# Rows of a batch placed five loads behind instead of three, and the next layer norm's scale sent along as a column

## The chip, the core and the metric

One NeuronCore of a Trainium2 chip runs the whole kernel. The metric is the device time of one execution in microseconds; less is better. The engines are TensorE (PE, with its weight loads as PEld), VectorE (DVE), ScalarE (ACT), GpSimd (POOL) and SyncE (SP), which issues most of the DMAs and does no arithmetic.

## The reference, cut to what matters

The input x is 16 batches of 256 tokens by 256 features. Everything is float32.

```
x = layernorm(x + attn(x))                 # linear attention, elu+1 features, 16 heads
x = layernorm(x + xattn(x, ctx, ctx))      # cross attention, one head, 77 context rows a batch
x = layernorm(x + ffn(x))

def layernorm(x):  m = mean(x); v = var(x);  return (x - m) / sqrt(v + 1e-5)

def ffn(hidden):                           # hidden [S=16, B=256, 256]
    ln1 = layernorm(hidden) * ln1_weight + ln1_bias
    h   = hidden + proj(causal_attention_over_S(qkv(ln1)))     # 16 heads, 4 key/value heads
    x   = layernorm(h) * ln2_weight + ln2_bias
    top2 of softmax(x @ router); 8 experts, each  gelu(x @ w1) @ w2
    return h + sum of the two experts' outputs times their gates
```

The output of the second layer norm goes straight into another layer norm (ln1), whose rows already have a mean of about zero and the variance v / (v + 1e-5), v being the variance that the second one measured.

## The kernel before

The program has five parts in a row: constants, `context_keys`, `two_attentions`, `batch_axis_attention` and `experts`. Each engine has its own program, in a fixed order, and they meet through semaphores.

`two_attentions` does the first two lines of the reference, one batch a turn, as a software pipeline. In turn n the engines work on different batches, each in the order of its own `step`:

- PE: keys times values of batch n, query projection of n+1, outputs of n-2, numerators of n (`L708`), the transpose of x1 of n-1 (`turn_x1`, `L735`), first half of keys and values of n+1, scores of n-1, the transpose of the attention of n (`turn_att`, `L717`), second half, `project_v` of n-1 (`L762`, it raises `v_mm`), output projection of n, transpose of the probabilities.
- DVE: `sum_1` of n-1 (`L600`), diagonal, `normalise_1` of n-1 (`L629`, it needs POOL's `rstd`), `q_combine` of n+1 (`L550`), `divide` of n, and then `sum_2` and the moments of n-2.
- ACT: two copies of n-2, then `normalise_and_store` of n-3 (`L513`), which writes the finished rows into `x2`, and then `q_features`, the copies and the exponentials.
- POOL: `root` of the first layer norm of n-1 (`L424`, `L426`), x1 plus a bias (`L440`), then, once `x_tok` of n+1 has landed, the bias onto it (`L444`), `x_low` of n+2 (`L431`), `root` of the second layer norm of n-2, and `scaled_mean` and `shift` of it (`L452`, `L454`).

`x2` has two buffers, taken by turns, so batch k+2 is written where batch k was. `normalise_and_store(k)` therefore waits until the DMAs that took batch k-2 away have landed:

```
wait(act, x2_out[k.par], k.turn * T * 16)
```

SP's queue is one list, written out by hand. `load(n)` issues, in this order, the x_t of batch n+2 (after POOL's `x_low` of n), x_tok of n (after DVE's `sum_1` of n-2, `L392`), ctx of n (after PE's `project_v` of n-2, `L395`), and a sixteenth of the expert weights (two DMAs of 256 KB, `L383` and `L385`). `place_rows(k)` (`L404`) waits for `x2_ready` of batch k and moves it with two DMAs of 128 rows into `resid`, each into four partitions of 32 rows. The queue before is `load(n)`, `place_rows(n-3)`, `load(n+1)`, and so on.

`batch_axis_attention` does the attention over the batch axis and the router, in eight groups of 512 tokens. DVE takes `first_statistics` of `resid` (`L1091`, `L1094`), POOL turns them into `rstd_x` and `shift_x` (`L942` to `L946`), and ACT's `first_rows` (`L977`) applies them. DVE's `add` (`L1167`) of a group waits for PE's projection (`L1345`) and for POOL's `residual` of the group before. `experts` runs 71 tiles of 128 tokens and then the last layer norm; the change touches only how it addresses `resid`.

Of the kernel before, what the change touches and what calls it, by code (L numbers as in the profile page):

```python
# [282 lines left out]
def two_attentions(nc, mem_all, dram, const, kept, keep):  # L283


    with ExitStack() as stack:
# [32 lines left out]
        x2 = [m.sb(f"x2_{i}", [P, T, D]) for i in range(2)]  # L319
# [5 lines left out]
        scaled_mean, shift = m.sb("scaled_mean", [P, T]), m.sb("shift", [P, T])  # L325
        rstd = [m.sb(f"rstd{i}", [P, T]) for i in range(2)]
# [17 lines left out]
         prob_t_ready, xv_ready, x2_ready, mean_scaled, shift_ready, dve_step) = (m.sem(n) for n in (  # L344
             "ones_set", "q_mm", "kv_mm", "sum_mm", "num_mm", "out_mm", "q_exp", "kv_act", "att_mm", "q_ready", "k_ready",
             "diag_ready", "att_ready", "att_high", "att_split", "x_high", "x_split", "bias_added", "x1_ready", "x1_bv_ready", "x1_t_mm", "s_mm", "p_t_mm", "v_mm",
             "o_mm", "x1_t_ready", "sc_ready", "exp_done", "prob_t_ready", "xv_ready", "x2_ready", "mean_scaled", "shift_ready", "dve_step"))
# [17 lines left out]
        with nc.Block() as block:  # L365

            @block.sync
            def _(sp):
                def load_x_t(k):
                    wait(sp, x_split, k.n - 1)  # L370
                    sp.dma_start(x_t[k.par][:, :, :], dram["x_t"][:, :, bass.ds(k.n * N, N)]).then_inc(x_t_in[k.par], 16)

                def load_later_weights():
                    for name in ("ln1_w", "ln1_b", "ln2_w", "ln2_b"):
                        sp.dma_start(keep[name][:, :], dram[name]).then_inc(keep["weights_in"], 16)
                    for name in ("w_qkv2", "w_router"):
                        sp.dma_start(keep[name][:, :, :], dram[name]).then_inc(keep["weights_in"], 16)
                    for half in range(2):
                        sp.dma_start(keep["w_proj"][half * P // 2:(half + 1) * P // 2, :, :], dram["w_proj"])\
                          .then_inc(keep["weights_in"], 16)  # L380

                def load_experts(k):
                    sp.dma_start(keep["w1"][:, k.n:k.n + 1, :], dram["moe_w1_rows"][:, k.n:k.n + 1, :])\  # L383
                      .then_inc(keep["experts_in"], 16)
                    sp.dma_start(keep["w2"][:, 2 * k.n:2 * k.n + 2, :], dram["moe_w2_rows"][:, 2 * k.n:2 * k.n + 2, :])\  # L385
                      .then_inc(keep["experts_in"], 16)

                def load(k):
                    if k.off(2).there:
                        load_x_t(k.off(2))  # L390
                    wait(sp, s_ready[0], k.n - 1)
                    sp.dma_start(x_tok[k.par][:, :, :], dram["x_rows"][:, bass.ds(k.n * T, T), :])\  # L392
                      .then_inc(x_tok_in[k.par], 16)
                    wait(sp, v_mm, k.n - 1)
                    sp.dma_start(ctx_b[k.par][:, :, :], dram["ctx_t"][:, :, bass.ds(k.n * CTX, CTX)])\  # L395
                      .then_inc(ctx_in[k.par], 16)
                    load_experts(k)

                def place_rows(k):

                    sp.wait_ge(x2_ready, k.n + 1)
                    for t in range(T):
                        eighths = slice(t * P // T + k.n, (t + 1) * P // T, B)
                        sp.dma_start(resid[eighths, :, :], x2[k.par][:, t, :]).then_inc(x2_out[k.par], 16)  # L404

                load(Batch(0, 0))
                load(Batch(0, 1))
                load_later_weights()
                for n in range(2, B + 3):
                    if n < B:  # L410
                        load(Batch(n // 2, n % 2))
                    if n >= 3:
                        place_rows(Batch((n - 3) // 2, (n - 3) % 2))

            @block.gpsimd
            def _(pool):
# [17 lines left out]
                def step(k):  # L434
# [25 lines left out]
            def _(act):  # L460
# [48 lines left out]
                def normalise_and_store(k):  # L509
                    wait(act, x2_out[k.par], k.turn * T * 16)  # L510
                    act.wait_ge(shift_ready, k.n + 1)
                    for t in range(T):
                        ins = nc.scalar.activation(x2[k.par][:, t, :], s[1][:, t, :], ACT.Identity,  # L513
                                                   bias=shift[:, t:t + 1], scale=rstd[1][:, t:t + 1])
# [339 lines left out]
def batch_axis_attention(nc, mem_all, dram, const, keep):  # L854
# [4 lines left out]
    with ExitStack() as stack:  # L859
# [4 lines left out]
        stats_x, stats_h = m.sb("stats_x", [P, NI, 6]), m.sb("stats_h", [P, NI, 6])  # L864
        mv_x, mv_h = m.sb("mv_x", [P, NI, 2]), m.sb("mv_h", [P, NI, 2])
        var, mean = m.sb("var", [P, NI]), m.sb("mean", [P, NI])
        rstd_x, rstd_h = m.sb("rstd_x", [P, NI]), m.sb("rstd_h", [P, NI])
        shift_x, shift_h = m.sb("shift_x", [P, NI]), m.sb("shift_h", [P, NI])
# [27 lines left out]
        resid = keep["resid"]  # L896
# [12 lines left out]
        names = ("pool_const x_var h_var x_rstd h_rstd xh1_ready k_ready v_turned shift_done exp_done prob_ready "  # L909
# [4 lines left out]
        with nc.Block() as block:  # L914

            @block.gpsimd
            def _(pool):
# [21 lines left out]
                def root(which, g, mv, rstd, shift):  # L939

                    wait_apart(pool, s[f"{which}_var"], g + 1)
                    steps.chain(nc.gpsimd.tensor_scalar(var[:, :], mv[:, :, 1], EPS, None, ALU.add))  # L942
                    wait(pool, s["xh1_ready" if which == "x" else "xh2_ready"], g)
                    steps.chain(nc.gpsimd.tensor_tensor(rstd[:, :], var[:, :], const["minus_half"][:, :], ALU.pow))
                    steps.chain(nc.gpsimd.tensor_tensor(mean[:, :], mv[:, :, 0], rstd[:, :], ALU.mult))
                    nc.gpsimd.tensor_scalar(shift[:, :], mean[:, :], -1.0, None, ALU.mult).then_inc(s[f"{which}_rstd"], 1)  # L946
# [5 lines left out]
                def residual(g):  # L952
                    pool.wait_ge(s["h_ready"], 2 * g + 2)
                    for i in range(2):
                        rows = resid[:, g * NI + 2 * i:g * NI + 2 * i + 2, :]
                        nc.gpsimd.tensor_tensor(rows, rows, h_rows[:, 2 * i:2 * i + 2, :], ALU.add).then_inc(s["keep_done"], 1)

                for n in range(-2, GROUPS + 2):
                    if there(n + 2):
                        root("x", n + 2, mv_x, rstd_x, shift_x)  # L960
                    if there(n - 3) and n < GROUPS:
                        scatter(n - 3, range(0, 3))
                    if there(n - 1):
                        root("h", n - 1, mv_h, rstd_h, shift_h)
# [6 lines left out]
            def _(act):  # L971
                act.wait_ge(keep["weights_in"], 128)

                def normalise(g, which, rows, out, rstd, shift, ready):
                    act.wait_ge(s[f"{which}_rstd"], g + 1)
                    for u in range(NI):
                        ins = nc.scalar.activation(out[:, u, 0:D], rows(u), ACT.Identity, bias=shift[:, u:u + 1],  # L977
                                                   scale=rstd[:, u:u + 1])
                    ins.then_inc(ready, 1)

                def first_rows(g):
# [4 lines left out]
                    normalise(g, "x", lambda u: resid[:, g * NI + u, :], xh1, rstd_x, shift_x, s["xh1_ready"])  # L986

                def second_rows(g):
# [5 lines left out]
                    normalise(g, "h", lambda u: h_rows[:, u, :], xh2[g % SENDS], rstd_h, shift_h, s["xh2_ready"])  # L994
# [91 lines left out]
            def _(dve):  # L1086
                steps = Steps(dve, s["dve_step"])

                def statistics(rows, stats, mv, ready):
                    for u in range(NI):  # L1090
                        last = steps.mark(nc.vector.bn_stats(stats[:, u, :], rows(u)))  # L1091
                    steps.need_apart(last)
                    for u in range(NI):
                        ins = nc.vector.bn_aggr(mv[:, u, :], stats[:, u, :])  # L1094
                        if u < NI - 1:
                            steps.mark(ins)
                    ins.then_inc(ready, 1)

                def first_statistics(g):
                    wait(dve, s["x_rstd"], g)  # L1100
                    statistics(lambda u: resid[:, g * NI + u, :], stats_x, mv_x, s["x_var"])

                def second_statistics(g):
                    wait(dve, s["h_rstd"], g)
                    steps.need(added[g])
                    statistics(lambda u: h_rows[:, u, :], stats_h, mv_h, s["h_var"])
# [53 lines left out]
                def add(g, i):  # L1160
# [5 lines left out]
                    x = resid[:, g * NI:(g + 1) * NI, :].rearrange("p (y i) d -> p y i d", i=2)[:, :, i, :]  # L1166
# [54 lines left out]
                for par in range(2):  # L1221
                    dve.wait_ge(keep["x2_out"][par], B // 2 * T * 16)
                for n in range(-3, GROUPS + 2):
# [12 lines left out]
                    if there(n + 3):  # L1236
                        first_statistics(n + 3)
# [156 lines left out]
def experts(nc, mem_all, dram, const, keep):  # L1394

    with ExitStack() as stack:
# [78 lines left out]
        def end_vector(dve, steps):  # L1475
# [9 lines left out]
            for j, (first, wide) in enumerate(TURNS):  # L1485
# [4 lines left out]
                steps.chain(V.tensor_tensor(rows, rows, keep["resid"][:, first:first + wide, :], ALU.add))  # L1490
# [379 lines left out]
def decoder_kernel(nc, dram):  # L1870
    with ExitStack() as stack:
# [15 lines left out]
        keep = {"resid": m.sb("resid", [P, TILES, D]), "x2_out": [m.sem(f"x2_out{i}") for i in range(2)],  # L1887
# [85 lines left out]
```

## Time and profile before

| | us |
|---|---|
| median of 3 runs (842.98 to 848.88) | 844.51 |
| the profiled execution: its time | 846.86 |
| its span, first to last instruction | 844.8 |
| busy in the span: PE, PEld | 639.8, 543.7 |
| busy in the span: DVE, ACT, POOL | 569.7, 392.6, 305.9 |
| issue to landing, median on the page: `x_tok` (256 KB) | 7.2 |
| the same: a load of expert weights (256 KB) | 3.1 |
| the same: a load of `xm` (130.5 KB, rows of 1044 bytes) | 2.1 |

The profiled execution took 846.86 us, of which 2.1 us lie outside the span. All times of rows are us from the start of the span. `two_attentions` runs from about 36 to 286, `batch_axis_attention` from there to about 500, and `experts` from there to the end. Idle time of an engine matters only where the chain of work passes through it, so the busy shares alone say little here.

### The profile page before, as it was taken

The numbers are of one execution on the slowest core, as the hardware profiler recorded it, in microseconds if no ns is written. First come the engines' busy times: TensorE is split into PE (matmuls) and PEld (weight loads), VectorE is DVE, ScalarE is ACT, GpSimd is POOL, SyncE is SP. The second block draws the span as 40 slices with busy tenths as digits, with TensorE's granted clock in tenths as the row PEclk, the third lists the DMA queues.
The fourth block names the chain that finished last, engine by engine and source line by source line (L and its number), as shares of the span: only waits on it lengthen the run. The fifth ranks groups of instructions, "written<-read, shape, count | busy, mean of one in ns | idle before, by whom it ended". The sixth has DMA issues, their size and how long they took to land. (4 is left out here: it accounts for less than half of the span.)

```text
span 844.8 us, 19043 instructions
## 1 busy us (share of the span) xinstructions
PE 639.8 (76%) x5128; PEld 543.7 (64%) x5137; DVE 569.7 (67%) x1917; ACT 392.6 (46%) x922; POOL 305.9 (36%) x407
## 2 busy tenths in 40 slices
PE   4889878888886188988986502999999999999000
PEld 3669767677774066766765401888888888888000
DVE  1257777777675266788886359777777777776672
ACT  1335534445443255665543235555555555554132
POOL 0025343443443201366666652222222222222341
PEclk9889999999997599999996655999999999999555
DMA  5142434334331100011111123122222222221674
GB/s 184 35 142 84 101 98 96 102 87 110 78 95 26 25 1 3 2 40 53 53 53 64 52 102 126 58 75 75 75 75 75 75 75 75 75 73 50 229 245 131
DMA packets 48604, 69.17 MB, mean 82 GB/s; under 512 B 10576, under 2 KB 35280, under 8 KB 48560
## 3 DMA queue, kind: packets, MB, share of 16 engines
q1 hardware_dynamic: 40144, 46.29, 19.7%
q0 software_dynamic: 6480, 17.87, 5.7%
q10 hardware_dynamic: 1936, 4.46, 1.8%
q8 instruction: 24, 0.39, 0.2%
q14 instruction: 20, 0.16, 0.1%
HBM read 40.21 MB, written 24.19 MB: 76 GB/s over the span
## 5 line engine op out<-in xcount | busy, mean ns | idle before, releaser
L1569 POOL DMA_INDIRECT results<-all_w_qkv,ex_home x71 | 67.8, 955 | 203.9 <-DVE all_w_qkv L1709 198.6
L1608 ACT ACTIVATE ex_hid_hi<-ex_p_t 128x256 fp32r<-128x256 f32 x142 | 46.9, 382 | 77.9 <-PE ex_p_t L1765 77.9
L144 PE MATMUL ex_p_y<-ex_w_hi,ex_hid_hi 128*128 x284 | 81.6, 287 | 1.1 <-DVE ex_hid_lo L1701 1.1
L849 POOL DMA_INDIRECT dispatched<-all_xh,all_slot_u x64 | 68.1, 1064 | 35.6 <-issue 16.6
L145 PE MATMUL ex_p_y<-all_w,ex_hid_hi 128*128 x284 | 80.3, 283 | 0.0
L146 PE MATMUL ex_p_y<-ex_w_hi,ex_hid_lo 128*128 x284 | 79.7, 281 | 0.0
L1709 DVE TENSOR_SCALAR all_w_qkv<-ex_p_y,ex_gate 128x256 f32<-128x256 f32 x71 | 34.4, 484 | 50.8 <-PE ex_p_y L146 50.8
L144 PE MATMUL ex_p_h<-ex_w_hi,ex_x_hi 128*128 x142 | 63.1, 444 | 0.5 <-DVE ex_x_lo L1694 0.5
L144 PEld LDWEIGHTS ex_p_y<-ex_w_hi,ex_hid_hi 128*128 128x128 f32 x284 | 53.6, 189 | 13.3 <-issue 10.2
L1595 ACT ACTIVATE ex_xm_t<-ex_p_x,all_ln_b,all_ln_w 128x128 f32<-128x128 f32 x142 | 57.6, 466 | 7.5 <-PE ex_p_x L1746 7.5
L1602 ACT ACTIVATE all_w_proj<-ex_p_h 128x512 f32<-128x512 f32 x71 | 42.5, 598 | 39.0 <-PE ex_p_h L146 39.0
L146 PE MATMUL ex_p_h<-ex_w_hi,ex_x_lo 128*128 x142 | 56.8, 400 | 0.0
L145 PE MATMUL ex_p_h<-all_w,ex_x_hi 128*128 x142 | 56.7, 399 | 0.0
L1701 DVE TENSOR_TENSOR ex_hid_lo<-ex_p_t,ex_hid_hi 128x256 fp32r<-128x256 f32 x142 | 53.6, 419 | 1.5 <-ACT ex_hid_hi L1608 0.3
L145 PEld LDWEIGHTS ex_p_y<-all_w,ex_hid_hi 128*128 128x128 f32 x284 | 53.7, 189 | 0.2
L146 PEld LDWEIGHTS ex_p_y<-ex_w_hi,ex_hid_lo 128*128 128x128 f32 x284 | 53.8, 190 | 0.0
L444 POOL TENSOR_TENSOR at_x_tok<-at_x_tok,shared_b_out 128x512 f32<-128x512 f32 x16 | 21.1, 1320 | 89.7 <-DMA at_x_tok<-in_x_dram 89.7
L1746 PE MATMUL ex_p_x<-all_identity,ex_xm 128*128 128x128 f32 x142 | 27.9, 279 | 28.3 <-DMA ex_xm<-dispatched 27.3
L1765 PE MATMUL ex_p_t<-all_identity,all_w_proj 128*128 128x128 f32 x284 | 46.0, 285 | 0.8 <-ACT all_w_proj L1602 0.7
L1269 PE MATMUL ba_bank<-ba_xn_t,all_w_qkv 128*64 128x256 f32 x384 | 45.5, 395 | 1.0 <-ACT ba_xn_t L999 1.0
L513 ACT ACTIVATE at_x<-at_s,at_shift,at_rstd 128x256 f32<-128x256 f32 x32 | 17.5, 593 | 48.6 <-POOL at_shift L454 48.5
L1269 PEld LDWEIGHTS ba_bank<-ba_xn_t,all_w_qkv 128*64 128x64 f32 x384 | 28.3, 142 | 15.3 <-issue 1.6
(244 smaller groups left out, 1852.4 us busy)
## 6 DMA issues: line engine op xcount, KB each, us to landing
ex_xm<-dispatched SPq DMA_DIRECT2D x71, 130.5 KB, 2.1
all_w<-in_moe_w_dram SPq DMA_DIRECT2D x32, 256.0 KB, 3.1
all_w<-results SPq DMA_DIRECT2D x12, 512.0 KB, 7.0
shared_x_t<-in_x_t_dram SPq DMA_DIRECT2D x16, 256.0 KB, 7.1
at_x_tok<-in_x_dram SPq DMA_DIRECT2D x16, 256.0 KB, 7.2
all_resid<-at_x SPq DMA_DIRECT2D x32, 128.0 KB
out_dram<-all_w ACTq DMA_DIRECT2D x6, 512.0 KB
dispatched<-all_tail SPq DMA_DIRECT2D x8, 261.0 KB
```

What stands on the lines that cost most here:

```text
L144: nc.tensor.matmul(out, a_hi, b_hi, start=(start and i == 0), stop=False)
L145: nc.tensor.matmul(out, a_hi, b_lo, start=False, stop=False)
L146: ins = nc.tensor.matmul(out, a_lo, b_hi, start=False, stop=(stop and i == len(pairs) - 1))
L849: nc.gpsimd.indirect_dma_start(out=dram["dispatched"], out_offset=bass.IndirectOffsetOnAxis(ap=keep["slot_u"][g % SENDS][:, u, k:k + 1], a ...
L1269: ins = nc.tensor.matmul(out[HALF * i:HALF * (i + 1), :], w_qkv[:, c, which * HALF:(which + 1) * HALF], tiles[:, :, i, :], start=(c == 0), ...
L1569: nc.gpsimd.indirect_dma_start(out=dram["results"], out_offset=bass.IndirectOffsetOnAxis(ap=home[par][:, 0:1], axis=0), in_=ym[par], in_of ...
L1595: ins = nc.scalar.activation(xm_t[par][:, c, :], p_x[:, c, :], ACT.Identity, bias=keep["ln2_b"][:, c:c + 1], scale=keep["ln2_w"][:, c:c + 1])
L1602: nc.scalar.activation(hid[par], p_h[par][:, :], ACT.Gelu_apprx_tanh).then_inc(s["hid_ready"], 1)
L1608: nc.scalar.activation(hid_hi[par][:, cs, :], p_t[half], ACT.Copy).then_inc(s["hid_high"], 1)
L1701: V.tensor_tensor(hid_lo[par][:, cs, :], p_t[half], hid_hi[par][:, cs, :].bitcast(F32), ALU.subtract).then_inc(s["hid_split"], 1)
L1709: V.tensor_scalar(ym[par], p_y[par][:, 0:D], gate[par][:, 0:1], None, ALU.mult)\
L1765: ins = nc.tensor.transpose(p_t[half][:, c, :], hid[par][:, cols], const["identity"][:, :])
```

## The change

In `two_attentions` the placing of batch k stands in SP's queue behind `load(k+5)` and no longer behind `load(k+3)`. `x2` and `resid` get a 257th column. POOL works out, from the second layer norm's own variance and `rstd`, what the first layer norm of the next part would measure (`v * rstd * rstd`), adds eps, takes the power -0.5, and writes it into that column of `x2` with four more instructions. The last of them waits, like ACT's rows, until the buffer's earlier batch has been placed. `place_rows` waits for both. In `batch_axis_attention` DVE's `first_statistics` and POOL's `root("x", ...)` are gone, and ACT's `first_rows` multiplies by the column and adds nothing.

```
             # two_attentions
-        x2 = [m.sb(f"x2_{i}", [P, T, D]) for i in range(2)]
+        x2 = [m.sb(f"x2_{i}", [P, T, D + 1]) for i in range(2)]
...
                 def place_rows(k):
                     sp.wait_ge(x2_ready, k.n + 1)
+                    sp.wait_ge(x2_scale_ready, k.n + 1)
...
-                for n in range(2, B + 3):
+                BEHIND = 5
+                for n in range(2, B + BEHIND):
                     if n < B:
                         load(Batch(n // 2, n % 2))
-                    if n >= 3:
-                        place_rows(Batch((n - 3) // 2, (n - 3) % 2))
+                    if n >= BEHIND:
+                        place_rows(Batch((n - BEHIND) // 2, (n - BEHIND) % 2))
...
             # POOL, at the end of its step, batch old = n - 2
                         nc.gpsimd.tensor_tensor(scaled_mean, mv[1][:, :, 0], rstd[1], ALU.mult)...
+                        nc.gpsimd.tensor_tensor(own_var[:, :], mv[1][:, :, 1], rstd[1][:, :], ALU.mult).then_inc(own_var_step, 1)
                         wait_apart(pool, mean_scaled, old.n + 1)
                         nc.gpsimd.tensor_scalar(shift[:, :], scaled_mean[:, :], -1.0, None, ALU.mult).then_inc(shift_ready, 1)
+                        done = old.n * 3
+                        pool.wait_ge(own_var_step, done + 1)
+                        nc.gpsimd.tensor_tensor(own_var[:, :], own_var[:, :], rstd[1][:, :], ALU.mult).then_inc(own_var_step, 1)
+                        wait_apart(pool, own_var_step, done + 2)
+                        nc.gpsimd.tensor_scalar(own_var[:, :], own_var[:, :], EPS, None, ALU.add).then_inc(own_var_step, 1)
+                        pool.wait_ge(own_var_step, done + 3)
+                        wait(pool, x2_out[old.par], old.turn * T * 16)
+                        nc.gpsimd.tensor_tensor(x2[old.par][:, :, D], own_var[:, :], const["minus_half"][:, 0:T], ALU.pow)\
+                          .then_inc(x2_scale_ready, 1)
...
             # batch_axis_attention
-                    if there(n + 2):
-                        root("x", n + 2, mv_x, rstd_x, shift_x)
...
-                    normalise(g, "x", lambda u: resid[:, g * NI + u, :], xh1, rstd_x, shift_x, s["xh1_ready"])
+                    for u in range(NI):
+                        rows = resid[:, g * NI + u, :]
+                        ins = nc.scalar.activation(xh1[:, u, :], rows[:, 0:D], ACT.Identity, scale=rows[:, D:D + 1])
+                    ins.then_inc(s["xh1_ready"], 1)
...
-                    if there(n + 3):
-                        first_statistics(n + 3)
...
-        keep = {"resid": m.sb("resid", [P, TILES, D]), ...
+        keep = {"resid": m.sb("resid", [P, TILES, D + 1]), ...
```

## Rows read from the trace of the kernel before

**Rows 1.** Waits of the engines, 60 to 250: us in total, times, longest.

```profile
POOL at_x_tok L444 <- DMA at_x_tok<-in_x_dram: 74.4, 11, 7.2
DVE at_x L629 <- POOL at_rstd L426: 31.5, 14, 3.0
```

**Rows 2.** Timeline of DVE: start, duration; two turns' first instruction.

```profile
81.08 0.69 DVE L600 TENSOR_TENSOR at_s<-at_p_out_att,at_x_tok 128x512 f32<-128x512 f32 x1 [0.33 <-PE at_p_out_att L146]
92.14 0.69 DVE L600 TENSOR_TENSOR at_s<-at_p_out_att,at_x_tok 128x512 f32<-128x512 f32 x1 [0.30 <-PE at_p_out_att L146]
```

**Rows 3.** Timeline of SP's queue: start and duration of DMA issues.

```profile
90.74 0.59 SPq L395 DMA_DIRECT2D at_ctx_b<-in_ctx_t_dram  x1
...
134.34 0.59 SPq L395 DMA_DIRECT2D at_ctx_b<-in_ctx_t_dram  x1
...
135.61 0.43 SPq L385 DMA_DIRECT2D all_w<-in_moe_w_dram  x1
141.82 1.22 SPq L404 DMA_DIRECT2D all_resid<-at_x  x2
...
143.74 0.60 SPq L392 DMA_DIRECT2D at_x_tok<-in_x_dram  x1
149.50 0.58 SPq L395 DMA_DIRECT2D at_ctx_b<-in_ctx_t_dram  x1
...
254.79 25.66 SPq L404 DMA_DIRECT2D all_resid<-at_x  x8
```

**Rows 4.** Timeline of all engines, one turn in the middle.

```profile
136.41 1.26 POOL L444 TENSOR_TENSOR at_x_tok<-at_x_tok,shared_b_out 128x512 f32<-128x512 f32 x1 [7.08 <-DMA at_x_tok<-in_x_dram]
...
139.23 0.71 POOL L426 TENSOR_TENSOR at_rstd<-at_var,all_minus_half 128x2 f32<-128x2 f32 x1
...
140.02 0.20 POOL L452 TENSOR_TENSOR at_scaled_mean<-at_mv,at_rstd 128x2 f32<-128x2 f32 x1
...
140.69 0.22 POOL L424 TENSOR_SCALAR at_var<-at_mv 128x2 f32<-128x2 f32 x1
140.71 1.09 ACT L513 ACTIVATE at_x<-at_s,at_shift,at_rstd 128x256 f32<-128x256 f32 x2 [4.08 <-POOL at_shift L454]
...
141.90 0.73 DVE L629 TENSOR_SCALAR at_x<-at_s,at_mv,at_rstd 128x256 f32<-128x256 f32 x2 [2.79 <-POOL at_rstd L426]
...
143.95 0.60 PE L735 MATMUL at_p_sum_x<-all_identity,at_x 128*128 128x128 f32 x4
...
146.63 0.60 PE L717 MATMUL at_p_out_att<-all_identity,at_att 128*128 128x128 f32 x4
```

**Rows 5.** Line L404, the placing: duration min/median/max ns, first and last start us.

```profile
L404 SPq DMA_DIRECT2D all_resid<-at_x x32: 520/577/686, 83.2 to 279.9; - x32
```

**Rows 6.** Half-microsecond windows: us, engines' busy us, then PEclk, DMA share, GB/s.

```profile
139.50:140.00 0.50, 0.50 (x4) 0.50 (x4) 0.00 (x0) 0.00 (x0) 0.44 (x1) 0.50 0.00 0
...
143.00:143.50 0.50, 0.50 (x6) 0.48 (x5) 0.50 (x1) 0.00 (x0) 0.50 (x1) 1.00 0.21 29
...
259.50:260.00 0.50, 0.20 (x1) 0.20 (x2) 0.50 (x3) 0.20 (x2) 0.00 (x0) 1.00 0.27 49
...
260.50:261.00 0.50, 0.50 (x7) 0.50 (x6) 0.25 (x2) 0.00 (x0) 0.08 (x1) 1.00 0.00 0
```

**Rows 7.** Timeline of PE, DVE and ACT, from the last project_v to the next part.

```profile
258.23 1.03 PE L762 MATMUL at_p_num_v<-shared_w_v,at_ctx_b 128*77 128x256 f32 x4
...
285.97 1.41 DVE L1091 BATCH_NORM_STATS2 ba_stats_x<-all_resid 128x6 f32<-128x256 f32 x4 [9.66 <-DMA all_resid<-at_x]
...
290.10 2.07 ACT L977 ACTIVATE ba_xh<-all_resid,ba_shift_x,ba_rstd_x 128x256 f32<-128x256 f32 x4 [10.77 <-POOL ba_shift_x L946]
```

**Rows 8.** Timeline of PE and DVE in batch_axis_attention, around the add of group 3.

```profile
375.00 3.73 PE L1345 MATMUL ba_bank<-all_w_proj,ba_o_t 64*128 64x256 f32 x32 [0.75 <-ACT ba_o_t L1051]
...
378.52 1.39 DVE L1091 BATCH_NORM_STATS2 ba_stats_x<-all_resid 128x6 f32<-128x256 f32 x4
...
380.31 0.66 DVE L1167 TENSOR_TENSOR ba_h_rows<-ba_bank,all_resid 128x512 f32<-128x512 f32 x1
```

More of the change, by code:

```diff
@@ L895, in batch_axis_attention @@
             keep[n] for n in ("xh2", "slot_u", "count", "experts", "segments", "one_e", "tile_no", "tail"))
-        resid = keep["resid"]
+        resid, x2_out = keep["resid"], keep["x2_out"]
         def there(g):
@@ L937, in _, with root @@
                 steps = Steps(pool, s["pool_step"])
[L939 to L946, printed above, removed]
+                def root(g):
+                    wait_apart(pool, s["h_var"], g + 1)
+                    steps.chain(nc.gpsimd.tensor_scalar(var[:, :], mv_h[:, :, 1], EPS, None, ALU.add))
+                    wait(pool, s["xh2_ready"], g)
+                    steps.chain(nc.gpsimd.tensor_tensor(rstd_h[:, :], var[:, :], const["minus_half"][:, :], ALU.pow))
+                    steps.chain(nc.gpsimd.tensor_tensor(mean[:, :], mv_h[:, :, 0], rstd_h[:, :], ALU.mult))
+                    nc.gpsimd.tensor_scalar(shift_h[:, :], mean[:, :], -1.0, None, ALU.mult).then_inc(s["h_rstd"], 1)
                 def scatter(g, tiles):
@@ L963, in _ @@
                     if there(n - 1):
-                        root("h", n - 1, mv_h, rstd_h, shift_h)
+                        root(n - 1)
                         residual(n - 1)
@@ L972, in _ @@
                 act.wait_ge(keep["weights_in"], 128)
[L974 to L979, printed above, removed]
+                for par in range(2):
+                    act.wait_ge(x2_out[par], B // 2 * T * 16)
                 def first_rows(g):
@@ L993, in second_rows @@
                             bank_of.wait_full(act, "h", g - SENDS, c)
-                    normalise(g, "h", lambda u: h_rows[:, u, :], xh2[g % SENDS], rstd_h, shift_h, s["xh2_ready"])
+                    act.wait_ge(s["h_rstd"], g + 1)
+                    for u in range(NI):
+                        ins = nc.scalar.activation(xh2[g % SENDS][:, u, 0:D], h_rows[:, u, :], ACT.Identity,
+                                                   bias=shift_h[:, u:u + 1], scale=rstd_h[:, u:u + 1])
+                    ins.then_inc(s["xh2_ready"], 1)
                 def turned(g, what, out, scale, bias, ready):
@@ L1087, in _ @@
                 steps = Steps(dve, s["dve_step"])
[L1089 to L1101, printed above, removed]
                 def second_statistics(g):
@@ L1221, in _ @@
                 for par in range(2):
-                    dve.wait_ge(keep["x2_out"][par], B // 2 * T * 16)
-                for n in range(-3, GROUPS + 2):
+                    dve.wait_ge(x2_out[par], B // 2 * T * 16)
+                for n in range(-1, GROUPS + 2):
                     if there(n):
@@ L1489, in end_vector @@
                 steps.chain(V.tensor_tensor(rows, rows, more, ALU.add))
-                steps.chain(V.tensor_tensor(rows, rows, keep["resid"][:, first:first + wide, :], ALU.add))
+                steps.chain(V.tensor_tensor(rows, rows, keep["resid"][:, first:first + wide, 0:D], ALU.add))
                 wait(dve, shift_ready, j - 1)
@@ L1886, in decoder_kernel @@
         const = constants(nc, m, dram)
-        keep = {"resid": m.sb("resid", [P, TILES, D]), "x2_out": [m.sem(f"x2_out{i}") for i in range(2)],
+        keep = {"resid": m.sb("resid", [P, TILES, D + 1]), "x2_out": [m.sem(f"x2_out{i}") for i in range(2)],
                 "w1": m.sb("w1", [P, E * C, F]), "w2": m.sb("w2", [P, E * K4, D]), "experts_in": m.sem("experts_in"),
```

23 lines of the change are left out of this document (11 added, 12 removed).

## The prediction

> **What bounds the kernel now.** I read the views in this order: the page's 40 slices (where are the parts, and who is busy in each), the waits of the attention part (who waits for whom), the start of one instruction a turn (how long is a turn), and the timelines of one turn and of SP's queue (what closes the circle). The change touches only `two_attentions` and `batch_axis_attention`, so the part from about 500 on is left as it is.
>
> In the attention part the longest wait is POOL's for `x_tok`, 74.4 us in 11 turns, and behind it DVE waits 31.5 us for POOL's `rstd` [rows 1]. The turn from 81.08 to 92.14 took 11.06 us [rows 2]. It already had every kind of instruction in it, but no placing ahead of its loads. The turn from 134.34 to 149.50, measured at SP's issue of ctx, took 15.2, and it is one of the longer ones [rows 3]. I name the moment of that issue C(n); it follows `project_v` in PE's turn n. C(3) is 90.74, C(6) 134.34, C(7) 149.50 [rows 3]. C(15) has no load, so I take the end of its `project_v`, 258.23 + 1.03 = 259.3 [rows 7]. Twelve turns in 168.5 us are 14.0 a turn.
>
> The circle that makes it so: ACT writes x2 at 140.71, SP places it at 141.82 and only then issues `x_tok` at 143.74; an `x_tok` lands some 7 us later (7.2 by the median; the one issued a turn before freed POOL at 136.41 after 7.08 us of idle), and POOL then adds the bias, splits x and does both roots, until ACT may write the next x2 and DVE may normalise at 141.90 [rows 3, 4]. So 1.1 + 1.9 + 7.2 + 4.3 = 14.5 us. The placing in front of the loads is what holds a turn.
>
> **The moved placing: what it takes away.** Behind `load(n+5)` it no longer makes a load wait for x2. Alone this would give a free turn back, and C(4) comes at 90.74 + 11.06 = 101.8, since the first placing now stands behind C(4).
>
> **What it puts in the place of that.** This decides the sum. `place_rows(k)` stands behind `load(k+5)`, and that holds the wait for `project_v` of batch k+3, thus C(k+4). But x2 has two buffers: ACT writes batch k+2 in its turn k+5, as the third thing of the turn, and POOL writes its column as the last thing of its turn k+4. Both wait until batch k has been placed. Behind POOL's wait stands the `root` of the first norm for turn k+5, and for it waits DVE's `normalise_1`, and behind that in DVE's order `divide`; PE waits for x1 and for `divide`, and `project_v` of this turn comes after both. That gives C(k+5), and so a new circle with one placing in each turn. I sum it from C(n) to C(n+1).
>
> 1. From C to the second placing DMA's issue. ctx, w1 and w2 come first; w2 is issued at 135.61 and takes 0.43, so it ends 1.70 after C (134.34) [rows 3], and the first placing DMA takes 0.6: 2.3 us.
> 2. From that issue to landing. The last placing was issued at 279.9 [rows 5], and DVE, which waits for it, began at 285.97 [rows 7]: 6.1 us. Its place is now behind 512 KB of expert weights: 0 to 1.5 more, and I take 0.7, as traffic of the weights and the start of the placing overlap by about that. Bound below: the pair first issued at 254.79 [rows 3] has its last traffic before 260.5 [rows 6], 5.7 after the first issue; were the landing seen at once, C to landing is 1.7 + 5.7 = 7.4. Above it is 8.4 + 1.5 = 9.9. I take 9.1, nearest to the one placing whose waiter the trace shows.
> 3. From landing to x1. POOL's power and the gap behind it, 140.02 - 139.23 = 0.79; from the next root's first instruction to DVE's start, 141.90 - 140.69 = 1.21; DVE 0.73 [rows 4]. Together 2.7 us. (ACT's way is as long or shorter: 1.09 for x2 [rows 4], then two passes of the queries.)
> 4. From x1 to the next C. PE from `turn_x1` at 143.95 to 149.50 is 5.55 when it is held by nothing [rows 3, 4]. But `turn_att` needs `divide`: x1 was ready at 142.63, and `turn_att` started at 146.63 [rows 4], of which about 0.5 was PE's own queue; 3.5 + (149.50 - 146.63 = 2.87) = 6.3. Then the clock: PE stood idle for two microseconds before 139, and the granted clock was 0.50 at 139.5, at 1.2 GHz, and 1.00 again at 143.0 [rows 6]. In the new turn PE has finished its early work at about C + 6 and x1 comes at C + 12, so a longer idle stands right in front of this stretch; some 3.5 us of it at half clock cost up to 1.2 more. 6.3 to 7.5; I take 7.1.
>
> The new turn is 9.1 + 2.7 + 7.1 = 18.9 us, with bounds 7.4 + 2.7 + 6.3 = 16.4 and 9.9 + 2.7 + 7.5 = 20.1. The placings of batches 0 to 10 stand behind loads, so 11 turns go at this pace, C(4) to C(15): 101.8 + 11 x 18.9 = 309.7 instead of 259.3, **+50.4 us**. Later placings have no load in front and are early enough; the drain after C(15) stays as it is.
>
> The placings' traffic: before, the DMA share of a lone pair is 0.27 of 16 engines [rows 6], so about four engines carry it, with the 4 destination partitions of each DMA. The Trainium skill (DMA: Bandwidth & Descriptors, "Why a DMA increments its semaphore by 16 and not by 1") says that the number of engines is the largest number up to 16 that divides both sides' slowest dimension, 4 here; by that the slow landing stays in the changed kernel, and the trace agrees with its 0.27.
>
> **POOL's four new instructions.** Two products and an addition, each about like the 0.20 of the scaled mean, and a power of 0.71 [rows 4]: 1.3 us, some 1.7 with their waits. In the circle all but the power lie ahead of the landing, while POOL waits; that power is in the sum. If the circle did not exist, POOL has slack in a free turn. In the last batch they are not covered: the column is ready about 0.8 us after ACT's rows, and the last placing waits. +0.8, bounds 0.3 and 1.7. The 257th column in DVE's, ACT's and POOL's reads of `resid` changes no element count: 0.
>
> **The next part.** DVE's first statistics at 285.97 and POOL's root behind them end at ACT's start at 290.10 [rows 7]. ACT now starts when the rows have landed: -4.1. In the loop DVE loses 380.31 - 378.52 = 1.8 us of work in each of five turns, but `add`, which follows, mostly waits anyway: in groups 0 and 1 for PE and POOL, in 2 for POOL's `residual`. In group 3 it could start at the end of PE's projection, 375.00 + 3.73 = 378.73 [rows 8], which leaves 1.3 to 1.5; in group 4 PE ends as DVE does. I take -1.3, bounds 0 and -4.
>
> **Sum.** +50.4 + 0.8 - 4.1 - 1.3 = +45.8 us on the profiled execution of 846.86, which lies 2.4 above the median. From the median, 844.5 + 45.8 = **890 us**. With the short circle of 16.4 C(15) is 282.2: +22.9 - 4.6 = +18, 863. With 20.1 it is 322.9: +63.6 - 4.6 = +59, 904.
>
> **The rivals.**
>
> *The free loop (faster).* The placing lands in time, and nothing takes the place of the old wait. Twelve turns of 11.06 are 132.7 instead of 168.5, -35.8, and with the rest -40.4: 804 us. ACT wants the buffer about 0.9 us after DVE's turn begins, which is about C + 2.3. So it decides for itself at a landing within 2.3 us of C, and its issue alone ends there. For it: nothing waited for `x2_out` in the loop before. Against: there the placing of batch k stood in turn k+3, with two turns to land in. Chance 0.08.
>
> *The short landing.* The circle is there, but a placing lands like a weight load of the pair's size, 3.1 us after its issue by the median on the profile's page, thus C to landing is 2.3 + 3.1 = 5.4. The turn is 5.4 + 2.7 + 7.1 = 15.2, C(15) 269.0: +9.7 - 4.6, 850 us. Against it stand the four engines and the 6.1 us. Chance 0.05.
>
> *Dear rows.* A placed row is 1028 bytes and no longer begins at multiples of 1024. At worst each goes as two pieces and the traffic of a pair, at most the 5.7 us above, doubles; at best nothing changes, as the 1044-byte rows of `xm` suggest, which land in a median of 2.1 us. Near that end I take 1.0 us a pair, and the turn grows by it: 45.8 + 11.0, 901 us. Chance 0.12. The Trainium skill (DMA: Bandwidth & Descriptors, "How a descriptor splits into AXI transactions") says that a piece which doesn't start at a multiple of 256 bytes begins its reading below its start, so that 1028 bytes would take five transactions and not four; that estimate, a quarter more on 5.7 us, is 1.4 a turn, 906 us. No row of before has a placing of this kind.
>
> *No change in the loop.* SP's loads turn out to wait for something else for as long, and only the next part gains: 840 us. Chance 0.02.
>
> **How the numbers follow.** The forecast has 0.73, and dear rows 0.12. The range of 8 in 10 takes in both, with the bounds of the landing and of the clock: 863 to 912, the upper end being 904 with the price of dear rows on most turns. A measurement of this kernel can tell about 1% from no change, 8.4 us. Faster by more: the free loop, 0.08. Within 1%: the part of the short landing that comes out below 853, and the last rival, 0.05. Slower: 0.87.
>
> **What would show it.** A turn of DVE's `L600` in the middle should be 16.4 to 20 us. POOL should stand before its new power, and ACT before x2 (`L513`), for some 6 us a turn, both until a placing has landed; the wait for `x_tok` should be nearly gone, and DVE should wait for POOL's `rstd` 5 us or more. The first free turns should last until C(4). In the next part ACT should begin as soon as the last rows are there. I am wrong in the main if ACT and POOL don't wait for `all_resid<-at_x`, and in the size if that landing is not about 9 us after ctx, or if PE's clock does not fall in the gap.

## The result, and the profile after

Four runs of the changed kernel took 902.99 us by the median (899.66 to 906.95), four of the kernel before 843.94 (842.98 to 848.88): a ratio of 1.070, interval 1.064 to 1.076. The profiled execution took 906.95, span 904.0, granted clock 0.852 over the span (before 0.883). The forecast was 890 us in a range from 863 to 912. In this text C(n) is again the moment of SP's issue of ctx in turn n, a turn is the time from one such issue to the next, and a placing is the pair of DMAs that moves one batch's rows from `x2` into `resid`.

First the waits of the engines in the changed kernel, 60 to 250 us (us in total, times, longest), to stand beside [rows 1]:

```profile
DVE at_x L643 <- POOL at_rstd L429: 59.8, 10, 8.6
ACT at_x L527 <- DMA all_resid<-at_x: 55.9, 7, 8.3
POOL at_x L467 <- DMA all_resid<-at_x: 51.5, 7, 7.7
PE at_p_sum_x L749 <- DVE at_x L643: 50.7, 7, 7.6
```

The wait for `x_tok`, 74.4 us before, is gone (the whole kernel has 7.7 us of it in 2 times, both before 60 us). In its place ACT, before it may write x2, and POOL, before its new power, both wait for a placing (`all_resid<-at_x`) in 7 turns of 7, and behind POOL wait DVE and behind DVE PE. Each of the four engines stands 7 to 9 us in such a turn, one behind the other.

Now one turn: SP's queue (start, duration of each issue), beside [rows 3]:

```profile
179.20 0.58 SPq L396 DMA_DIRECT2D at_ctx_b<-in_ctx_t_dram  x1
179.82 0.59 SPq L384 DMA_DIRECT2D all_w<-in_moe_w_dram  x1
180.46 0.43 SPq L386 DMA_DIRECT2D all_w<-in_moe_w_dram  x1
180.99 1.21 SPq L406 DMA_DIRECT2D all_resid<-at_x  x2
182.24 0.59 SPq L372 DMA_DIRECT2D shared_x_t<-in_x_t_dram  x1
182.88 0.59 SPq L393 DMA_DIRECT2D at_x_tok<-in_x_dram  x1
199.96 0.59 SPq L396 DMA_DIRECT2D at_ctx_b<-in_ctx_t_dram  x1
```

and the same turn on the four engines, beside [rows 4]:

```profile
184.28 0.63 PE L722 MATMUL at_p_num_p<-at_kv_sum,at_q 128*128 128x136 f32 x4
189.79 1.09 ACT L527 ACTIVATE at_x<-at_s,at_shift,at_rstd 128x256 f32<-128x256 f32 x2 [8.30 <-DMA all_resid<-at_x]
189.84 0.71 POOL L467 TENSOR_TENSOR at_x<-at_own_var,all_minus_half 128x2 f32<-128x2 f32 x1 [7.68 <-DMA all_resid<-at_x]
190.53 0.22 POOL L427 TENSOR_SCALAR at_var<-at_mv 128x2 f32<-128x2 f32 x1
190.84 0.71 POOL L429 TENSOR_TENSOR at_rstd<-at_var,all_minus_half 128x2 f32<-128x2 f32 x1
191.74 0.73 DVE L643 TENSOR_SCALAR at_x<-at_s,at_mv,at_rstd 128x256 f32<-128x256 f32 x2 [8.63 <-POOL at_rstd L429]
192.53 1.12 PE L749 MATMUL at_p_sum_x<-all_identity,at_x 128*128 128x128 f32 x4 [7.63 <-DVE at_x L643]
196.01 1.23 PE L759 MATMUL at_p_q_s<-shared_qk,at_x_t 128*128 x8
197.07 0.60 PE L731 MATMUL at_p_out_att<-all_identity,at_att 128*128 128x128 f32 x4
198.91 1.02 PE L776 MATMUL at_p_num_v<-shared_w_v,at_ctx_b 128*77 128x256 f32 x4
```

Follow one circle. Ctx is issued at 179.20, and the placing's two DMAs stand behind it and the weights, at 180.99 and about 181.6. PE ends its last early work at 184.9, and from then on no computing engine does anything until the placing has landed at 189.8. Then POOL's power, the root behind it, DVE's `normalise_1` (x1 ready at 192.47), PE's x1 work with `project_v` in it, and only behind that the next ctx at 199.96: 10.6 + 2.7 + 7.5 = 20.8 us. From C(4) = 97.24 to C(14) = 301.92 ten turns took 20.47 each, where [rows 3] have turns of 14 to 15.

The DMA engines and PE's clock in this turn, half a microsecond each (us, busy us by engine, PEclk, DMA share, GB/s), beside [rows 6]:

```profile
182.00:182.50 0.50, 0.50 (x7) 0.50 (x6) 0.40 (x4) 0.00 (x0) 0.16 (x1) 1.00 1.02 373
184.00:184.50 0.50, 0.50 (x6) 0.50 (x6) 0.00 (x0) 0.00 (x0) 0.00 (x0) 1.00 0.98 289
187.50:188.00 0.50, 0.00 (x0) 0.00 (x0) 0.00 (x0) 0.00 (x0) 0.00 (x0) 1.00 0.27 45
189.00:189.50 0.50, 0.00 (x0) 0.00 (x0) 0.00 (x0) 0.00 (x0) 0.00 (x0) 1.00 0.27 80
195.50:196.00 0.50, 0.50 (x2) 0.33 (x1) 0.03 (x1) 0.00 (x0) 0.00 (x0) 0.50 0.00 0
196.50:197.00 0.50, 0.50 (x7) 0.50 (x7) 0.00 (x0) 0.50 (x3) 0.00 (x0) 1.00 0.00 0
```

While weights, x_t and x_tok come in, all 16 DMA engines are busy; what is left at 187.5 is the share of 0.27 that a lone placing had before, some four engines. PE has had nothing to do since 184.9, and when x1 comes its granted clock is 0.50, 1.2 GHz, until about 196, some 3.5 us.

The end of the part and the start of the next. PE's last `project_v`, then ACT's first rows:

```profile
318.77 1.91 PE L776 MATMUL at_p_num_v<-shared_w_v,at_ctx_b 128*77 128x256 f32 x4
...
348.29 1.70 ACT L993 ACTIVATE ba_xh<-all_resid 128x256 f32<-128x256 f32 x4 [7.23 <-DMA all_resid<-at_x]
```

C(15) is 318.77 + 1.91 = 320.7, where it was 259.3 [rows 7]: +61.4. From there to the landing of the last rows it is 27.6 (before 26.7). The next part starts earlier behind the landing: its first `score_top` on DVE comes 15.5 us after it (348.29 to 363.79), before 20.4 (285.97 to 306.34), since the statistics and the root are gone. Up to the last group's `add` only 2.4 us of that remain in this execution: 348.29 to 525.23 = 176.9, before 285.97 to 465.34 = 179.4. The rest of the kernel is 0.7 shorter. 61.4 + 0.9 - 2.4 - 0.7 = 59.2 is the whole difference of the spans.

### The profile page after: what moved, and what is told of

The parts are those of the page before. It is cut to its first block and busy times, and to the rows that moved or that the text cites. A ratio compares the mean times of both kernels' runs of the same rounds, so it can differ in the third digit from the quotient of the medians.

```text
span 904.0 us, 19064 instructions
## 1 busy us (share of the span) xinstructions
PE 652.4 (72%) x5128; PEld 557.5 (62%) x5137; DVE 538.2 (60%) x1853; ACT 389.5 (43%) x922; POOL 319.6 (35%) x439
## 5 line engine op out<-in xcount | busy, mean ns | idle before, releaser
L749 PE MATMUL at_p_sum_x<-all_identity,at_x 128*128 128x128 f32 x64 | 15.9, 396 | 80.7 <-DVE at_x L643 80.7
L643 DVE TENSOR_SCALAR at_x<-at_s,at_mv,at_rstd 128x256 f32<-128x256 f32 x32 | 11.8, 410 | 93.0 <-POOL at_rstd L429 93.0
L749 PEld LDWEIGHTS at_p_sum_x<-all_identity,at_x 128*128 128x128 f32 x64 | 10.3, 197 | 83.6 <-DVE at_x L643 53.6
```

## The experiments

Each ratio is to the kernel before on the same chip. The first four experiments ran on one chip (the kernel before there: 843.92), the other four on another (847.01), so between the two groups the ratios are to be compared and not the times.

| kernel | median us | ratio, interval | turn in the loop, us |
|---|---|---|---|
| kernel before | 843.94 | 1 | 14.5 |
| changed kernel | 902.99 | 1.070 (1.064 to 1.076) | 20.5 |
| move_alone | 892.42 | 1.055 (1.050 to 1.061) | 19.2 |
| column_alone | 846.12 | 1.002 (1.000 to 1.004) | 14.9 |
| behind4 | 820.51 | 0.974 (0.971 to 0.977) | 12.8 |
| slot | 806.10 | 0.955 (0.951 to 0.958) | 11.3 |
| land_first | 900.20 | 1.062 (1.057 to 1.066) | 19.5 |
| weights_behind | 901.15 | 1.066 (1.062 to 1.071) | 20.1 |
| alone_on_queue | 876.60 | 1.034 (1.031 to 1.037) | 17.7 |
| slot_no_column | 808.47 | 0.956 (0.952 to 0.960) | 11.1 |

The turn is the mean over the ten turns from C(4) to C(14), in the profiled execution of each.

### Which half of the change costs: move_alone and column_alone

move_alone is the kernel before with the loop of five behind and nothing else:

```
-                for n in range(2, B + 3):
+                BEHIND = 5
+                for n in range(2, B + BEHIND):
                     ...
-                    if n >= 3:
-                        place_rows(Batch((n - 3) // 2, (n - 3) % 2))
+                    if n >= BEHIND:
+                        place_rows(Batch((n - BEHIND) // 2, (n - BEHIND) % 2))
```

> The kernel before with only the placing moved behind load(n+5); no column, and the next part still takes its statistics. My theory (a placing lands 10.6 us after C, and ACT must wait for it in every turn): the circle is still there, but only ACT waits in it, not POOL. From the landing: ACT 1.1 and 1.1, DVE's q_combine 0.7 and divide 1.6, PE 2.9 to the next C, about 7.9 instead of 10.1, so a turn of about 18.3 instead of 20.5, and 880 to 890 us. Rival (the column is what costs: POOL's wait and the 1028-byte rows): no circle with rows of 1024 bytes and no wait on POOL, a turn of 11 to 14.5 and 805 to 850 us.

column_alone is the changed kernel with the old distance:

```
-                BEHIND = 5
+                BEHIND = 3
```

> The changed kernel with the placing back behind load(n+3); the column and the removed statistics stay. My theory: the old circle over x_tok is back and a little longer, as a placing also waits for POOL's power (0.5 to 0.7 a turn, so about 15 us a turn in the middle), less about 5 us at the start of the next part: 842 to 852 us. Rival (the column costs): 890 us or more.

The move alone costs 48.5 us (892.42 to 843.92), 2.4 more than the upper end of what was expected; the column alone costs 2.2, at the edge of what can be told. So the move is the cause. column_alone's ten turns take 4.3 us more than those of the kernel before (148.8 for 144.5), and its next part needs 4.1 us less to the last `add` (175.3 for 179.4): the two nearly cancel. In move_alone the waits of 100 to 250 us show the same landing without POOL's power behind it:

```profile
ACT at_x L514 <- DMA all_resid<-at_x: 63.2, 8, 8.1
DVE at_q L551 <- ACT at_r_q L466: 56.4, 8, 7.2
PEld at_p_q_s L746 <- issue: 48.0, 8, 6.1
PE at_p_q_s L746 <- ACT at_x_t L491: 44.6, 8, 5.7
```

Only ACT waits for the placing; x1 is made in time. The circle closes over ACT's queue: behind x2 stand the queries and the copy of x1 turned (`x_t`), and PE waits for that. Averaged over ten turns, move_alone has C to the first placing 1.74, from there to ACT's start 8.34, from there to the next C 9.13: 19.2. The changed kernel has 1.80, 8.41 and 10.25: 20.5. So in this circle the column costs 1.1 us a turn more in the third piece, where POOL's power waits for the placing with the next root behind it.

### Whether the distance or the queue decides: behind4 and slot

behind4 has `BEHIND = 4`. By the circle, the placing of batch k then stands behind C(k+3), and ACT needs its buffer in turn k+5, a whole turn later.

> The changed kernel with the placing behind load(n+4). My theory: a placing has one turn more to land in (it is issued after C(k+3) and wanted after C(k+4) + 2.3), so nobody waits for it. But x_tok is issued right behind the placing and lands 7.5 to 8 us later; from C over x_tok, POOL's bias, split and two roots to the x1 of the turn after the next is about 19.6, and 7.0 more to C, over two turns: 13.3 a turn, 825 to 840 us. Rival (no landing is ever quick enough with two buffers): as slow as the changed kernel, 895 us and more. Rival (free loop): 11.1 a turn, 805 us.

slot keeps the five, but puts the placing inside the load, ahead of the wait for `project_v`:

```
-                def load(k):
+                def load(k, place=lambda: None):
                     ...
                       .then_inc(x_tok_in[k.par], 16)
+                    place()
                     wait(sp, v_mm, k.n - 1)
```

with `load(Batch(n // 2, n % 2), lambda: place(n))` in the loop, where `place(n)` is the placing five behind.

> The changed kernel, still five loads behind, but the placing stands inside the load, between x_tok and the wait for project_v ahead of ctx. My theory: it is then issued at about 1 us into DVE's turn k+4 instead of at its end, lands some 8 us into that turn, and is wanted 4 us later; x_tok is not behind it either. No circle over a landing; what is left is POOL's longer list, about 1 us over a free turn of 11.06: 12 us a turn and 805 to 822 us. Rival (five loads behind is too late wherever it stands, as two buffers are too few): as slow as the changed kernel.

Both beat the kernel before: 820.51 (less than the 825 to 840 expected) and 806.10. What is left in behind4 is POOL's wait for `x_tok`, 26.5 us in 9 times from 100 to 250, as `x_tok` is still issued behind a placing. In neither does ACT or POOL show a wait for a placing between 60 and 250 us. SP's queue of slot shows why:

```profile
182.15 0.59 SPq L397 DMA_DIRECT2D at_ctx_b<-in_ctx_t_dram  x1
182.78 0.59 SPq L384 DMA_DIRECT2D all_w<-in_moe_w_dram  x1
183.42 0.43 SPq L386 DMA_DIRECT2D all_w<-in_moe_w_dram  x1
183.89 0.59 SPq L372 DMA_DIRECT2D shared_x_t<-in_x_t_dram  x1
184.53 0.59 SPq L393 DMA_DIRECT2D at_x_tok<-in_x_dram  x1
185.22 1.22 SPq L407 DMA_DIRECT2D all_resid<-at_x  x2
193.41 0.59 SPq L397 DMA_DIRECT2D at_ctx_b<-in_ctx_t_dram  x1
```

The placing is issued at 185.22, and the wait for `project_v`, which ends at 193.41, is now behind it and not ahead. That gives the placing 8 us more, and no issue stands late because of it. The turn is 11.3, near the free one of 11.06 in [rows 2]. So it was not the distance of five that cost, but that SP had to pass the wait for `project_v` before it could free x2.

slot_no_column is the kernel before with the same slot and no column:

> The kernel before (no column, the statistics stay) with the placing five loads behind, inside the load between x_tok and the wait for project_v. Against the same slot with the column (806 us) it shows what the column is worth where no circle hides it. My theory: POOL's four instructions cost at most 0.3 us a turn, 3 us in all, and the next part loses 4 to 5 us at its start without the column: 806 to 810 us. Rival (POOL's longer list holds the turn): a turn of 11.06 again and 800 to 804 us.

808.47, ratio 0.956 (0.952 to 0.960) beside slot's 0.955 (0.951 to 0.958): the totals can't tell the two apart, so nearly all of the gain lies in the order of the queue. The traces show that the column isn't without effect: its ten turns take 2.3 us more (113.4 for 111.1) and the stretch from C(14) to the landed rows 1.6 more (37.7 for 36.1), and against that the next part needs 6.9 us less to its last `add` (174.0 for 180.9). By these pieces slot would be 3 us ahead, which is within what the totals can't tell.

### Where the landing's extra time comes from: land_first, weights_behind, alone_on_queue

The landing in the circle was longer than forecast. land_first lets SP wait for each pair to land before it issues the next loads:

```
                         sp.dma_start(resid[eighths, :, :], x2[k.par][:, t, :]).then_inc(x2_out[k.par], 16)
+                    sp.wait_ge(x2_out[k.par], (k.turn + 1) * T * 16)
```

> The changed kernel with one wait more: behind each pair of placings SP waits until it has landed, before it issues the next loads. In the changed kernel the pair lands 8.2 us after its second issue, the last pair of the part, with nothing beside it, 6.4. Theory A (loads issued behind a placing share its four engines and push its landing back): the pair now lands 6.4 to 7 us after its second issue, a turn is 1.2 to 1.8 us shorter than 20.5, and the kernel gains 13 to 20 us from one wait more: 883 to 890. Theory B (the weights ahead of it do it, first come, first served): landing and turn as in the changed kernel, 900 to 905 us.

weights_behind takes the two loads of expert weights out of `load` and issues them behind the placing:

```
-                    load_experts(k)
...
                     if n >= BEHIND:
                         place_rows(Batch((n - BEHIND) // 2, (n - BEHIND) % 2))
+                    if n < B:
+                        load_experts(Batch(n // 2, n % 2))
```

> The changed kernel with the two loads of expert weights behind the pair of placings instead of ahead of it. The pair is issued 1.2 us sooner after C either way. Theory B (first come, first served): the pair lands 6.4 us after its second issue, C to landing is 7.6 instead of 10.6, a turn 17.5: 870 us. Theory A (later loads share the engines): 768 KB... of later loads, weights included, now push it back by 2 us or more, C to landing is 9.5, a turn 19.4: 891 us.

alone_on_queue has both edits, so that beside a landing pair there is only the ctx issued just ahead of it.

> Both edits together: the placings directly behind ctx, then the wait for their landing, then the weights and the next loads. By both theories the pair now lands as the last one of the part does, 6.4 us after its second issue, C to landing is 7.6, a turn 17.5, 870 us. This is the circle with a placing at its own speed. If it is much slower than that, the landing is not what sets the turn.

The totals were 900.20, 901.15 and 876.60. Against the changed kernel's 902.99 that is 2.8, 1.8 and 26.4 us; by the ratios, since the changed kernel ran on another chip, it is 7, 3 and 30. land_first's gain is barely clear of the noise and that of weights_behind isn't. By its time land_first looks like theory B, weights_behind is slower than both of its theories had it, and alone_on_queue is 6.6 above its 870. What the total hides, the turn's three pieces show, each the mean of ten turns (SP's queue and ACT's timeline of the profiled execution):

| | C to first placing issue | to ACT's start | to the next C | turn |
|---|---|---|---|---|
| changed kernel | 1.80 | 8.41 | 10.25 | 20.5 |
| land_first | 1.84 | 7.34 | 10.29 | 19.5 |
| weights_behind | 0.69 | 8.63 | 10.77 | 20.1 |
| alone_on_queue | 0.69 | 6.88 | 10.14 | 17.7 |

A pair with nothing behind it and only ctx ahead lands 6.88 after its first issue. Weights ahead of it add 0.46 to that (7.34) and 1.1 of issuing; the loads issued behind it add 1.07 more (8.41). So theory A holds for the larger share, and B for a smaller one. How the two split is less sure than their sum: in land_first the first eight landings took 7.10 on average, and the last two 7.95 and 8.70, for a reason that is open; over the first eight turns alone the weights add 0.2 and the loads behind 1.4 (6.90, 7.10, 8.51). In weights_behind the weights became such loads behind, so its landing did not shrink (8.63), only the issue came 1.1 earlier, and half of that was lost again in the third piece. There the row of PE that was 196.01 in the changed kernel reads

```profile
192.41 1.82 PE L761 MATMUL at_p_q_s<-shared_qk,at_x_t 128*128 x8
```

1.82 instead of 1.23 (and 1.01 in alone_on_queue): the granted clock is still 0.50 in all five half microseconds from 191.9 to 194.4. These are single turns; over the ten turns these eight matmuls take 1.37 on average in the changed kernel, 1.67 in weights_behind and 1.30 in alone_on_queue. So the two edits do not add up: each one alone leaves the other's loads on the engines.

The DMA share in windows of a microsecond from the first placing on, of land_first:

```profile
181.70:182.70 1.00, 1.00 (x11) 1.00 (x10) 0.97 (x3) 0.53 (x2) 0.76 (x5) 1.00 0.83 226
182.70:183.70 1.00, 1.00 (x11) 1.00 (x10) 0.90 (x7) 0.00 (x0) 0.19 (x1) 1.00 0.96 341
183.70:184.70 1.00, 1.00 (x8) 0.89 (x7) 0.14 (x2) 0.00 (x0) 0.00 (x0) 1.00 0.26 68
185.70:186.70 1.00, 0.00 (x0) 0.00 (x0) 0.00 (x0) 0.00 (x0) 0.00 (x0) 1.00 0.26 72
187.70:188.70 1.00, 0.00 (x0) 0.00 (x0) 0.00 (x0) 0.00 (x0) 0.00 (x0) 0.50 0.02 4
```

and of alone_on_queue:

```profile
173.50:174.50 1.00, 1.00 (x11) 1.00 (x11) 0.97 (x3) 0.56 (x2) 0.75 (x4) 1.00 0.35 60
175.50:176.50 1.00, 1.00 (x8) 0.89 (x7) 0.17 (x2) 0.00 (x0) 0.00 (x0) 1.00 0.30 52
177.50:178.50 1.00, 0.00 (x0) 0.00 (x0) 0.00 (x0) 0.00 (x0) 0.00 (x0) 1.00 0.21 36
```

Alone, where the first issue is at 172.47, the share is 0.2 to 0.35 of 16 engines until about 178.5. In land_first (first issue at 181.73) all 16 are first busy with the weights, and a share of about 0.26 goes on until about 187.7. In the changed kernel (180.99) it goes on until about 189.5, with x_t and x_tok in between.

land_first's loop is 10 us shorter over ten turns, and the whole only 2.8. Its part began later, the first ctx at 39.48 against 36.09 (nothing of the edit lies before that, and such starts differ from one profiled execution to the next), and C(4) at 102.25 against 97.24; from C(14) to the landed rows it needs 48.1 instead of 46.4, as its pairs at the end land one after the other. -10.0 + 5.0 + 1.8 = -3.2 is what the landing of the last rows shows (345.11 for 348.29).

## Why the prediction was right in sign, and 13 us short

**What bounds the kernel.** Shown. With the old wait gone, the first turns were free up to C(4), as the prediction had it: C(2), C(3), C(4) of the changed kernel are 74.73, 85.96, 97.24, 11.2 to 11.3 apart. slot shows that the free loop it named, 804 us, is there to be had: 806.10.

**The new circle.** Shown in mechanism: ACT and POOL wait for the placing, the wait for `x_tok` is gone, and the chain placing, power, root, x1, `project_v`, ctx is what a turn consists of. Taking `project_v` out of it (slot) gives 96.9 us back, 902.99 - 806.10.

**The size of a turn was off:** forecast 18.9, measured 20.5. By the prediction's steps:

- Step 1, C to the second placing's issue: 2.3 forecast, about 2.4 measured (1.80 and 0.6).
- Step 2, from that issue to landing, is the step that was furthest off: 6.1 + 0.7 = 6.8 forecast, 8.41 - 0.6 = 7.8 measured over ten turns (8.2 in the turn shown). The prediction asked only what stands ahead of the placing. For the weights ahead it took 0.7, and they cost 0.46. It left out the loads behind it, x_t and x_tok, which cost 1.07. And a pair with only ctx beside it took 6.88 - 0.60 = 6.28, not the 6.1 of the last pair before. 6.28 + 0.46 + 1.07 = 7.81.
- Step 3, landing to x1: 2.7 forecast, 2.7 measured.
- Step 4, x1 to the next C: 7.1 forecast, 7.5 measured. The clock's part is there as foretold, 0.50 for about 3.5 us behind x1, but the stretch as a whole is a little dearer: the circle's mean from ACT's start to the next C is 10.25 where the prediction's sum is 9.8.

1.1 and 0.45 make the 1.6 of the turn. Over the eleven turns it counted, C(4) to C(15), they took 223.4 us, 20.3 each, instead of 207.9: +15.5. Against it, C(4) came at 97.24, not 101.8, -4.6, and nearly all of that is chance: the part began 3.1 us earlier in the profiled execution (first ctx 36.09, before 39.16), and from there to C(1), where the change does nothing yet, it took 27.6 us and not 29.5. In the profiled executions of all ten kernels this stretch takes 24.9 to 29.6. Together +11.0 on C(15), 320.7 for 309.7.

**POOL's four instructions,** +0.8 at the end: C(15) to the landed rows grew by 0.9. In the loop the power is in the circle, as said; without it the circle would have closed over ACT at 19.2, a turn 1.25 shorter. The prediction had called ACT's way "as long or shorter", and it is shorter by that.

**The next part:** -4.1 and -1.3 forecast, -2.4 measured at the last `add`. The start gained 4.9. Of the turns of the loop, from one group's first `add` to the next, the second and third took 0.3 and 0.9 less, and the four later ones together 3.8 more. The rows that answer to [rows 8], of the same group 3:

```profile
432.70 3.72 PE L1341 MATMUL ba_bank<-all_w_proj,ba_o_t 64*128 64x256 f32 x32 [0.20 <-issue]
...
436.43 0.69 DVE L1165 TENSOR_TENSOR ba_h_rows<-ba_bank,all_resid 128x512 f32<-128x512 f32 x1 [1.33 <-PE ba_bank L1341]
```

DVE, rid of its statistics, stands 1.33 us for PE's projection. So the gap that the prediction saw is real, but PE ends the turn. The other traces bear out the forecast of -5.4 for this part, and show that this one execution lost about half of it again. From the landed rows to the last `add` the six other kernels without the statistics need 173.7 to 175.3, the three with them 179.4 (the kernel before) and 180.9 (move_alone and slot_no_column); the changed kernel has 176.9. Where it lies above its like, in the two turns from the `add` of group 3 to that of group 5, it took 44.0 us at a granted clock of 0.88. slot, behind4 and column_alone took 41.4 there at a clock of 1.00:

```profile
436.43:480.47 44.04, 39.27 (x525) 31.15 (x528) 34.21 (x107) 24.38 (x50) 26.07 (x29) 0.88 0.16 54
```

```profile
341.60:383.10 41.50, 35.65 (x527) 28.76 (x528) 34.28 (x107) 24.01 (x50) 25.54 (x29) 1.00 0.16 54
```

(the changed kernel, then slot). Why the clock fell in the one is open. Of the miss 3.0 us are here, most of it in these two turns.

11.0 from the loop, 3.0 from here, 0.1 from the drain and -0.7 from the rest of the kernel make 13.4, the difference of the measured 59.2 from the 45.8 forecast.

**The rivals.** The free loop fell: the placing does not land within 2.3 us of C but after 10.2. It is what an order without the wait ahead gives. The short landing fell with the 8.4 us. Dear rows had the nearest time, 901, and is wrong all the same; that it was nearest is luck. The last pair of the part lands with rows of 1028 bytes (the changed kernel) and of 1024 (move_alone). The placing line of the changed kernel and of move_alone (issues: min/median/max ns, first and last start):

```profile
L406 SPq DMA_DIRECT2D all_resid<-at_x x32: 529/574/697, 99.0 to 341.9; - x32
```

```profile
L404 SPq DMA_DIRECT2D all_resid<-at_x x32: 519/575/685, 103.5 to 329.2; - x32
```

and of the latter, on the timeline, DVE, which waits for that pair:

```profile
335.55 1.41 DVE L1092 BATCH_NORM_STATS2 ba_stats_x<-all_resid 128x6 f32<-128x256 f32 x4 [9.99 <-DMA all_resid<-at_x]
```

348.29 - 341.9 = 6.4 with the column, 335.55 - 329.2 = 6.4 without; and in the loop 8.41 beside 8.34. The 1.0 us a pair is not there. By the Trainium skill (DMA: Bandwidth & Descriptors, "How a descriptor splits into AXI transactions") 1028 bytes are five transactions where 1024 are four; the prediction's estimate from it was 1.4 us a pair, and neither comparison shows it. The rival that nothing changes in the loop fell too.

## What to carry to other kernels

When a step moves to a later place in an in-order queue, write down which waits it now stands behind, and who waits for the buffer that it frees: if that one feeds the wait, it is a circle whose length is the turn. Look for the slot, not the distance: here the same distance of five costs 7% behind the wait for `project_v` and gains 4.5% ahead of it. In the price of a transfer in such a circle, count also the loads issued right behind it, and take away both neighbours or none: one alone gave 2 to 7 us, both 26 to 30.

## What the runs showed of the hardware that I had not expected

- Loads issued after a DMA on the same queue delay its landing: 8.41 us from the first issue with x_t and x_tok behind it, 7.34 with SP held until it had landed. The Trainium skill (DMA: Bandwidth & Descriptors, "Queues, rings and completion order") says that each engine consumes descriptors in the order of its ring, and also that a later one may finish its write before an earlier one. It gives no price for this case, and by which way the later loads do it was not shown.
- A placing of two DMAs of 128 rows of 1 KB each, at a DMA share of about 0.27 of 16 engines, takes 6.3 us from the second issue with only ctx issued just ahead of it (alone_on_queue). That is twice the 3.0 from issue to landing by the median of a 256 KB load of weights on the page of the same run.
- The clock comes back sooner or later behind idle times of the same length. In ten turns of alone_on_queue PE had been idle for 4.4 to 4.8 us before x1, and the eight matmuls of the scores behind it (line `L762` there) took 1.01 us in five turns and 1.82 in two (from 149 to 151, at one of the latter, the granted clock was 0.50 throughout; from 185.5 on, at one of the former, it was 0.90 and then 1.00). The stretch from ACT's start to the next C was 9.6 to 9.9 us in the former and 11.1 in the latter. In the changed kernel the same matmuls (`L759`) took 1.17 to 1.62 behind 6.8 to 7.6 us of idle, and in weights_behind 1.82 in seven of ten turns behind 6.2 to 6.4. So the length of the idle time alone does not set the price.
